# A state-space layer with feed-forward: the copy of three carried inputs moves from GpSimd to VectorE

### What is the reference?

```python
xz = einsum('bld,ed->ble', x, W_in); xi, z = split(xz, 2)           # 512 channels each
xc = sum(xpad[:, k:k + L, :] * conv_w[:, k] for k in range(4))      # causal, 3 zeros in front
u  = silu(xc + conv_b)
dbl = einsum('blc,ec->ble', u, W_xproj)                              # -> dt, B, C
dt = softplus(dbl[..., :16] @ W_dt.T + b_dt)
h  = h * exp(dt * A) + (dt * u) * B                                  # 16 states per channel, over time
y  = (sum(h * C) + u * D_skip) * silu(z)
x  = layernorm(x + y @ W_out.T)
x  = layernorm(x + (silu(x @ wg.T) * (x @ wu.T)) @ wd.T)
```

### What does the change do?

`heads` leaves GpSimd's stream and stands in VectorE's, directly behind the last convolution step of the chunk (in the setup: ahead of the first convolution, and behind it). A small multiplication that stood in front of the copy on GpSimd goes. ScalarE's two waits for the head go to the new semaphore. GpSimd's stream now has nothing in it that waits for the convolution.

```diff
 # GpSimd
-            def heads(k):
-                wait(eng, v_conv, conv_steps(k, 0))
-                if k.index == 1:
-                    eng.wait_ge(f_conv, 1)
-                tt(spare_g[:, :], eps[:, :], minus[:, :], ALU.mult)
-                if k.parity:
-                    nc.gpsimd.tensor_copy(xi[:, :, 0:KW - 1], xi[:, :, T:T + KW - 1]).then_inc(g_head, 1)
-                else:
-                    nc.gpsimd.memset(xi[:, :, 0:KW - 1], 0.0).then_inc(g_head, 1)
-                if what == "heads" and head:
-                    heads(k + 2)
-            heads(k0)
-            heads(k0 + 1)
 # ScalarE
-                wait(eng, g_head, k.count(1, 1))
+                wait(eng, v_head, k.count(1, 1))
-                    wait(eng, g_head, (k + 3).count(1, 1))
+                    wait(eng, v_head, (k + 3).count(1, 1))
 # VectorE
+            def heads(k):
+                wait(eng, v_conv, conv_steps(k, 0))
+                if k.index == 1:
+                    eng.wait_ge(f_conv, 1)
+                if k.parity:
+                    nc.vector.tensor_copy(xi[:, :, 0:KW - 1], xi[:, :, T:T + KW - 1]).then_inc(v_head, 1)
+                else:
+                    nc.vector.memset(xi[:, :, 0:KW - 1], 0.0).then_inc(v_head, 1)
                 if what == "conv" and head:
                     conv(k + 1, i, part[0])
+                    if (i, *part) == (CB - 1, 1):
+                        heads(k + 2)
             k0 = Chunk(0, 0)
+            heads(k0)
             for cb in range(CB - 1):
                 conv(k0, cb, 0)
                 conv(k0, cb, 1)
+            heads(k0 + 1)
```

More of the change, by code:

```diff
@@ L418, in mamba_ffn @@
         a_y = sem("a_y"); a_x1T = sem("a_x1T"); a_th = sem("a_th"); a_o = sem("a_o"); a_set = sem("a_set")
-        v_h = sem("v_h"); v_x1 = sem("v_x1"); v_y = sem("v_y"); v_conv = sem("v_conv"); v_mn = sem("v_mn"); v_dt = sem("v_dt")
+        v_h = sem("v_h"); v_head = sem("v_head"); v_x1 = sem("v_x1"); v_y = sem("v_y"); v_conv = sem("v_conv"); v_mn = sem("v_mn"); v_dt = sem("v_dt")
         v_r1 = sem("v_r1"); v_s1 = sem("v_s1"); v_gs = sem("v_gs")
@@ L424, in mamba_ffn @@
         g_set = sem("g_set"); g_zero = sem("g_zero"); g_dr = sem("g_dr"); g_dc = sem("g_dc"); g_y = sem("g_y")
-        g_head = sem("g_head"); g_dtu = sem("g_dtu")
+        g_dtu = sem("g_dtu")
         g_n = [sem("g_n1"), sem("g_n2")]
```

### What did one profiled run look like?

How to read it: one execution, slowest core, us unless ns; L and a number is a source line. 1 busy time by engine, 2 the same in 40 slices (tenths; PEclk the granted TensorE clock), 3 DMA queues, 4 the chain that set the end, 5 groups by cost and what they waited for, 6 DMA issues and landing times.

```text
span 1810.2 us, 40427 instructions
## 1 busy us (share of the span) xinstructions
PE 1738.4 (96%) x15678; PEld 1214.1 (67%) x15678; DVE 1708.0 (94%) x2003; ACT 1714.3 (95%) x2907; POOL 1496.8 (83%) x852
## 2 busy tenths in 40 slices
PE   7779999999999999999999999999999999999897
PEld 3456676767667676676767667676676767667576
DVE  5989999999999999999999999999999999999974
ACT  6899999999999999999999999999999999999871
POOL 5887997979979797997979889797997979899750
PEclk9999999999999999999999999999999999999999
DMA  7040121304013040211304013030311304021000
GB/s 209 1 119 1 23 98 15 118 1 114 19 15 118 14 118 1 59 74 15 117 10 123 1 15 118 15 118 1 90 43 15 118 12 120 1 54 67 1 25 24
DMA packets 171487, 100.57 MB, mean 56 GB/s; under 512 B 139408, under 2 KB 157584, under 8 KB 163232
## 3 DMA queue, kind: packets, MB, share of 16 engines
q1 hardware_dynamic: 171296, 97.98, 18.9%
HBM read 88.52 MB, written 9.44 MB: 54 GB/s over the span
## 4 chain that ended last, share of the span: by engine, by line
PE 44%; ACT 28%; DVE 14%; issue 9%; POOL 4%; DMA 1%; SPq 0%; ACTq 0%; POOLq 0%; DVEq 0%
PE ring L1172 16%; PE tp L1151 13%; ACT decay L702 9%; ACT hT L709 8%; DVE h L913 7%; PE yb L1165 7%; PE ring L1264 4%; DVE acc L934 4%; POOL drive L568 3%; PE ring L1209 2%; ACT L739 2%; ACT acc L718 1%; ACT sz L739 1%; PE ring L1230 1%; ACT u L735 1%
## 5 line engine op out<-in xcount | busy, mean ns | idle before, releaser
L568 POOL TENSOR_TENSOR drive<-dtu,b_all 128x1024 f32<-128x1024 f32 x511 | 1217.1, 2417 | 9.7 <-DVE h L913 7.4
L702 ACT ACTIVATE decay<-dt,a_neg 128x512 f32<-128x512 f32 x1024 | 706.8, 718 | 9.5 <-DVE h L913 8.7
L1151 PEld LDWEIGHTS tp<-ident,h 128*128 128x128 f32 x4096 | 463.3, 141 | 251.4 <-issue 122.4
L913 DVE TENSOR_TENSOR_SCAN h<-decay,h,drive 128x512 f32<-128x512 f32 x512 | 620.8, 1268 | 8.7 <-ACT decay L702 4.5
L913 DVE TENSOR_TENSOR_SCAN h<-decay,drive 128x512 f32<-128x512 f32 x512 | 592.6, 1209 | 26.0 <-ACT decay L702 23.4
L709 ACT ACTIVATE hT<-tp 128x512 f32<-128x512 f32 x1024 | 596.8, 619 | 20.5 <-PE tp L1151 19.6
L1151 PE MATMUL tp<-ident,h 128*128 128x128 f32 x4096 | 564.2, 277 | 45.8 <-ACT hT L709 32.8
L1165 PE MATMUL yb<-hT,diag_c 128*32 128x128 f32 x8192 | 275.5, 277 | 6.5 <-ACT yt L730 5.3
L1165 PEld LDWEIGHTS yb<-hT,diag_c 128*32 128x32 f32 x8192 | 210.6, 110 | 82.0 <-issue 47.9
L1172 PE MATMUL ring<-xt,w_in 128*128 128x512 f32 x512 | 245.1, 602 | 2.4 <-ACT acc L750 2.4
L934 DVE SCALAR_TENSOR_TENSOR acc<-xi,cw,acc 128x512 f32<-128x512 f32 x189 | 160.0, 867 | 14.1 <-ACT xi L720 10.2
(11 more groups left out here) (134 smaller groups left out, 1669.0 us busy)
## 6 DMA issues: line engine op xcount, KB each, us to landing
b_all<-bc_scratch SPq DMA_DIRECT2D x63, 1024.0 KB, 6.9
xt<-in_xT SPq DMA_DIRECT2D x16, 512.0 KB, 4.4
res<-in_x SPq DMA_DIRECT2D x16, 512.0 KB, 5.8
out<-res SPq DMA_DIRECT2D x15, 512.0 KB, 2.9
c_col<-bc_scratch SPq DMA_DIRECT2D x256, 2.0 KB, 2.4
bc_scratch<-dbl SPq DMA_DIRECT2D x16, 64.0 KB, 1.6
b_all<-bc_scratch SPq DMA_DIRECT2D x2, 512.0 KB, 4.6
w_g<-in_w_gT SPq DMA_DIRECT2D x1, 768.0 KB, 7.0
```

Source lines behind the costliest of these rows:

```text
L568: tt(drive[:, j % 4, :, :], src, b_all[:, n:n + 2, :], ALU.mult).then_inc(g_dr, 1)
L702: act(decay[decay_slot(k.parity, i)][:, :], dt[:, cb, :], ACT.Exp, scale=a_neg[:, cb, n:n + 1]).then_inc(a_da, 1)
L913: nc.vector.tensor_tensor_scan(h[:, h_slot(k.parity, q), at:at + T, i % 4], decay[decay_slot(k.parity, i)][:, :], drive[:, (i // 2) % 4, i ...
L1151: last = nc.tensor.transpose(tp[g % 2][:, b * P:(b + 1) * P], h[:, h_slot(k.parity, q), t0:t0 + TS, :].rearrange("p t s -> p (t s)"), iden ...
```

### How long did it take before?

| what | us |
|---|---|
| median of 3 runs (lowest, highest) | 1813.12 (1812.05, 1816.79) |
| the profiled execution: its time, its span | 1811.88, 1810.2 |
| busy: TensorE, ScalarE, VectorE, GpSimd | 1738.4, 1714.3, 1708.0, 1496.8 |
| GpSimd idle in front of `heads`, waiting for the convolution | 161.7 in 15 chunks |
| VectorE idle waiting for a drive | 1.6 |
| convolution steps on VectorE | 189, 160.0 in all, 867 ns mean, 752 ns median |

### Did it help?

The kernel now needs 6.8% more time.

| | before | after |
|---|---|---|
| median, us (lowest, highest; 4 runs each) | 1812.59 (1811.39, 1816.79) | 1935.45 (1933.66, 1937.13) |
| ratio, 95% interval | | 1.0676 [1.0656, 1.0696] |
| span of the profiled execution | 1810.2 | 1931.7 |
| VectorE busy | 1708.0 | 1823.1 |
| GpSimd idle in front of `heads` / waiting for a scan | 161.7 / 7.4 | 0 / 282.5 |

What follows compares the result with a forecast made beforehand. VectorE was taken to set the pace where the change acts, with the chain of waits running through the convolution. A delay of 6.2 us in each of 14 chunks, 87 us, gave 1900 us, range 1850 to 1935.

Steps and rivals of the forecast that it cites:

- GpSimd's 11 us wait in front of the copy costs nothing by itself: GpSimd ahead of the head copy: its 11.00 us wait is free, as VectorE loses only 1.6 us waiting for drives.
- The copy itself is worth under 0.5 us per chunk either way: Head copy moved to VectorE, sparing ScalarE's first tanh two small instructions and a crossing: under 0.5 us per chunk either way.
- Steps and drives take turns, 2.15 us for each GpSimd instruction: Convolution steps on VectorE and drives on GpSimd, with operands in SBUF, alternate; each drive costs VectorE 2.15 us.
- The four meet the convolution: Without the wait, drives 13 to 15 and the dt-times-u product, 7.03 + 2.39 us of GpSimd work, move into the convolution.
- The up products wait, and most of the delay reaches the end, 6.2 us per chunk: TensorE, 96% busy, holds its up products for two gate steps behind the convolution; 6.2 us per chunk, 87 us over 14.
- The forecast's own price: VectorE's delay from three or four freed GpSimd instructions: 6.5 to 8.6 us per chunk in 14 chunks, plus 2 in the first.
- The strongest way to the other side, steps slipping through between drives, 1805 us: GpSimd's lead lets other contended steps run alone, convolution slips between drives, ending near 1805 us; chance of faster 0.05.

### Why was the prediction right about the turns, and wrong about the place and too low in its sum?

The main cause: the head copy on GpSimd had waited for the convolution, and that wait kept GpSimd silent while VectorE ran dt's maximum, four normalising steps and the convolution. Without it four GpSimd multiplications (three drives and the product of dt and u, 2.4 us each) run in that stretch, and VectorE stands behind each for about 2.0 us: 8.03 us in a steady chunk, in 14 chunks. Shown twice over: with only the wait put back and the copy left on VectorE the kernel took 1810.93 us against 1810.91, and with the copy left on GpSimd but its wait moved behind those four instructions it took 1931.74 (one run).

Point by point:

- *GpSimd's 11 us wait in front of the copy costs nothing by itself.* Right: VectorE's waiting for drives was 1.6 us before and 1.8 after; the freed time came back as 282.5 us of GpSimd waiting for scans.
- *The copy itself is worth under 0.5 us per chunk either way.* Right: with the copy moved and GpSimd's wait kept, the ratio to the kernel before was 0.9994 [0.9979, 1.0009].
- *Steps and drives take turns, 2.15 us for each GpSimd instruction*, read from two drives beside the first chunk's convolution. Right, and slightly dear: about 2.0 us. One wait alone is 3.16 - 1.20 = 1.96 us for dt's maximum, and about 2.0 us for a normalising step, which alone is 1.38 / 4 = 0.35 us. So what is paid is most of GpSimd's 2.37 us, whatever the length of VectorE's instruction; a shared rate would stretch both by one factor.
- *The four meet the convolution.* Wrong: they met dt's maximum and the first three normalising steps, which stand ahead of it, and the steady convolution kept its 8.24 us. The trace before already had the sign: GpSimd's 11.00 us of waiting ended at 1046.78, so it was free from 1035.78, ahead of dt's maximum (1036.04) and 2.7 us ahead of the convolution (1038.45). The place did not move VectorE's sum: held until the normalising steps were done, the same four met the convolution and cost it 8.02 us. The kernel then took 1951.1 us (one run), so the place did move the end.
- *The up products wait, and most of the delay reaches the end, 6.2 us per chunk.* This is the step that failed. The forecast's own price was 6.5 to 8.6 us for three or four instructions; it then took less than the lower one, for slack that no row showed. There were four, 8.03 us, and nothing was absorbed: the end moved by 122.9 / 14 = 8.8 us per chunk, the 8.03 and, on top, 0.6 us of VectorE waiting for ScalarE's tanh (8.2 / 14) and 0.1 for the copy. TensorE stood for 7.0 us per chunk, not at the up products but earlier in its order, at the turn of the normalised rows. Four instructions at the forecast's price, 14 x 8.6 + 2 = 122 us, would have given 1935; its 1900 was 35 us low, and its range ended at 1935, just under the median.
- *The strongest way to the other side, steps slipping through between drives, 1805 us.* Did not happen: VectorE got just one instruction in between two of GpSimd's.

The Trainium skill, page "SBUF — State Buffer", section "SBUF: two separate sides", calls the SBUF ports that VectorE and GpSimd share "an **exclusive lock**, not a bandwidth split", held for a whole instruction, and names VectorE instructions with two SBUF inputs (against a GpSimd instruction that reads SBUF) or in a mode that uses both ports as those that need them. The trace agrees: dt's maximum (3.16 us against 1.20) and the convolution steps (16.27 us against 8.25, where the four GpSimd instructions met them) read two tensors in SBUF and waited. The gate steps, with one of their two tensors in PSUM, did not: in the kernel before two of them took 1.29 us beside GpSimd's drives, and in the changed kernel two took 1.29 us while GpSimd stood idle. The normalising steps waited with one tensor in SBUF (1903 ns mean against 491). That they run in a mode which uses both ports is inferred from the page's rule; no run here shows the mode.

### What carries over to other kernels?

An idle stretch of an engine that is off the path can be what keeps another engine fast. Before a wait is taken from GpSimd, look at what its next instructions will run beside: where VectorE has a dense block on SBUF operands there, count most of a GpSimd instruction's length (here 2.0 of 2.37 us) for each one set free, and take no discount unless a row shows slack on every engine behind it. Read the price from a place in the same trace where the two already meet.

### What did the runs show of the hardware that was not expected?

In these profiles a wait for the other engine stands in no list of waits: it is inside the instruction's duration. The normalising step's median went from 409 to 2426 ns with 0.0 us of idle time before it, so a mean far above the least of the same shape is the sign.

The stall also cost TensorE its clock for a moment. Stretches of the changed kernel, one steady chunk (us, busy time with counts of TensorE, its weight loads, VectorE, ScalarE and GpSimd, granted clock, DMA share, GB/s):

```profile
1095.00:1107.00 12.00, 11.56 (x104) 6.98 (x104) 11.77 (x14) 11.38 (x18) 11.92 (x10) 1.00 0.00 1
1107.00:1115.10 8.10, 0.98 (x9) 0.74 (x8) 8.10 (x6) 2.91 (x5) 7.51 (x3) 0.76 0.00 0
1115.10:1119.00 3.90, 3.87 (x45) 3.09 (x46) 3.79 (x6) 1.38 (x3) 0.00 (x0) 0.62 0.00 0
1119.00:1125.00 6.00, 5.63 (x45) 3.26 (x47) 5.57 (x9) 5.97 (x11) 0.00 (x0) 1.00 0.00 1
```

TensorE was busy for 0.98 of 8.10 us, and the clock fell to a mean of 0.76 there and 0.62 in the next 3.9 us, that is, partly at the lower of its two levels (1.2 and 2.4 GHz). The 32 sums after the wait took 1.94 us, at full clock 1.08:

```profile
1098.14 1.08 PE L1164 MATMUL yb<-hT,diag_c 128*32 128x128 f32 x32
...
1115.13 1.08 PE L1246 MATMUL ring<-ident,res 128*128 128x128 f32 x4 [7.15 <-DVE res L964]
1116.14 1.94 PE L1164 MATMUL yb<-hT,diag_c 128*32 128x128 f32 x32
```

This is a consequence of the stall and not its cause: VectorE's block was already longer by 8.03 us, and its convolution beside the low clock still took 8.24 us. Whether the slower sums add to the 0.6 us per chunk that VectorE waits for the tanh, no run separates.
